# A feature-interaction tower: the leftover field pairs of layer 1 made once a tile, and two more weight chunks in f32r passes

### What is the reference?

```python
# e: (2048, 39, 16), 39 table rows for each sample; W1: (128, 39, 39), W2: (128, 128, 39)
e  = jnp.stack([tbl_0[ids[:, 0]], ..., tbl_38[ids[:, 38]]], axis=1)
x1 = relu(einsum('bhd,bmd,shm->bsd', e, e, W1) + b1)     # layer 1
x2 = relu(einsum('bhd,bmd,shm->bsd', x1, e, W2) + b2)    # layer 2
h  = concatenate([x1.sum(-1), x2.sum(-1), dense_ctx], axis=1)
h  = maximum(h @ W_top1 + b_top1, 0)
h  = maximum(h @ W_top2 + b_top2, 0)
y  = h @ W_top3
```

### What does the change do?

It splits four of the six pair chunks (2 to 5) into high and low parts instead of two (4 and 5): they are multiplied in three f32r passes instead of as one f32 matmul. All six chunks have 128 rows (chunks 4 and 5 had 117), the leftover shrinks from 36 pairs to 18, and these are made once for a whole tile, the four quarters on 32 rows each, with three row copies for every quarter. The second accumulating DMA of each slab adds four lanes (256 KB) instead of three (192 KB), so VectorE folds a slab in one operation over 640 elements instead of two, and then takes four short steps for a quarter instead of two. ScalarE, not VectorE, copies the fields of a tile, VectorE's own copy of them is gone, and the two reductions of a tile become pairs of additions. At the start the fields are copied, turned, and written to DRAM in five blocks while the gather goes on, ScalarE's queue carries half of the first quarter's spreads, and the first quarter's leftover pairs are used as f32, without copies. In the top layers some waits sit on single banks and the dense part comes behind all four first parts. The places in the quarter move for nearly all of this work.

```diff
-SPLIT = (4, 5)
+SPLIT = (2, 3, 4, 5)
 NS = len(SPLIT)
 SHIFTED = CHUNK_SHIFTS * FIELDS
 EXTRA = P - SHIFTED
-EXTRA_OTHERS = 2
-K18, K19 = SHIFTS - 2, SHIFTS - 1
...
-REST_PAIRS = 2 * sum(n for _, n in REST_FIRST)
-REST = REST_PAIRS + 1
+EXTRA_STEP = 2
+EXTRA_SHIFT = CHUNK_SHIFTS * CHUNKS
+REST_HALF = 9
+REST_PARTNER = EXTRA_SHIFT + 4
+REST_RUNS = [(0, 1, 1, REST_PARTNER, REST_HALF, 2), (REST_HALF, 1, 4, REST_PARTNER, REST_HALF, 2)]
+REST_PAIRS = 2 * REST_HALF
+REST = P // QUARTERS
...
-MORE = 3 * S2
-LEVELS = 2
-FOLDS = LEVELS * QDIMS + 3
-FIELDS_AT = (2, 3)
-TURN_AT = (2, 9)
-KEEP_AT = (3, 0)
-PAIRS_AT = {(1, 9): (2, 0), (3, 1): (2, 1), (3, 3): (2, 2), (3, 9): (2, 3),
-            (0, 1): (1, 4), (0, 3): (1, 5)}
-USE_AT = {(3, 0): (2, 0), (3, 5): (2, 1), (3, 8): (2, 2), (0, 2): (1, 3),
-          (1, 0): (1, 4), (1, 2): (1, 5), (1, 4): (1, CHUNKS)}
-HIGH_AT = {(0, 2): (1, 4), (0, 5): (1, 5)}
-LOW_AT = {(0, 6): (1, 4), (0, 9): (1, 5)}
-REST_AT = {(1, 1): (2, 0)}
-REST_HIGH_AT = {(2, 2): (2, 0)}
-REST_LOW_AT = {(2, 6): (2, 0)}
...
-FIRST_X1_AT = (2, 2)
-X1_AT = (1, 5)
-SPLIT_AT = (2, 1)
-FOLD_AT = {(0, 3): [2], (0, 6): [3], (1, 3): [4], (1, 6): [5], (2, 3): [6], (2, 6): [7, 8], (2, 9): [9],
-           (3, 1): [10], (3, 3): [0], (3, 6): [1]}
-P1_AT = (1, 9)
+MORE = 4 * S2
+FOLDED = LANES - MORE // S2 - 5
+FOLDS = QDIMS + 5
+FIELDS_AT = (2, 4)
+TURN_AT = (3, 2)
+KEEP_AT = (3, 4)
+LATER_AT = (1, 4)
+SOONER_AT = (1, 4)
+USE_ORDER = [0, 1, 2, 3, CHUNKS, 4, 5]
+PAIRS_AT = {(3, 6): (2, 0), (3, 9): (2, 1), (0, 1): (1, 2), (0, 3): (1, 3), (1, 1): (1, 4), (1, 3): (1, 5)}
+USE_AT = {(0, 0): (1, 0), (0, 4): (1, 1), (1, 4): (1, 2), (1, 6): (1, 3), (1, 8): (1, CHUNKS),
+          (2, 2): (1, 4), (2, 5): (1, 5)}
+HIGH_AT = {(0, 4): (1, 2), (0, 7): (1, 3), (1, 5): (1, 4), (1, 7): (1, 5)}
+LOW_AT = {(0, 6): (1, 2), (0, 9): (1, 3), (1, 6): (1, 4), (1, 9): (1, 5)}
+REST_AT = (1, 2, 1)
+REST_HIGH_AT = (1, 2, 5)
+REST_LOW_AT = (1, 3, 9)
...
+HEAD_ORDER = [2, 3, 4, 5, 0, 1]
+FIRST_PAIRS_AT = {(0, 3): (1, 2), (0, 6): (1, 3), (0, 9): (1, 4), (1, 1): (1, 5), (1, 3): (1, 0), (1, 6): (1, 1)}
...
+X1_AT = (2, 7)
+SPLIT_AT = (2, 9)
+FOLD_AT = {(0, 3): [1], (1, 3): [2], (2, 3): [3], (2, 6): [4, 5], (3, 1): [6, 7], (3, 3): [8, 0]}
+P1_AT = (0, 9)
...
 def chunk_runs(c):
     i, j = c % ONES, c // ONES
-    runs = [(u, CHUNK_SHIFTS, one_first(i), other_first(j, u), FIELDS) for u in range(CHUNK_SHIFTS)]
-    if j < EXTRA_OTHERS:
-        runs.append((SHIFTED, 1, one_first(i), other_first(j, CHUNK_SHIFTS), EXTRA))
-    return runs
+    runs = [(u, CHUNK_SHIFTS, one_first(i), other_first(j, u), FIELDS, 1) for u in range(CHUNK_SHIFTS)]
+    return runs + [(SHIFTED, 1, one_first(i), extra_first(j), EXTRA, EXTRA_STEP)]
...
-        def spread_rest(eng, q):
-            p, at, row = q % 2, 0, DIM * P
-            for m, n in REST_FIRST:
-                partner = (m + K18) % FIELDS
-                eng.dma_start(rest_one[at:at + 2 * n, p, :],
-                              from_dram(q, m, [row, n], [0, 2])).then_inc(rest_spread[p], 16)
-                eng.dma_start(rest_other[at:at + 2 * n, p, :],
-                              from_dram(q, partner, [row, n], [row, 2])).then_inc(rest_spread[p], 16)
-                at += 2 * n
+        def spread_rest(eng):
+            row = DIM * P
+            for q in range(QUARTERS):
+                rows_of = slice(REST * q, REST * q + REST_PAIRS)
+                eng.dma_start(rest_pairs[rows_of, :],
+                              from_dram(q, 1, [3 * row, 2], [2 * row, REST_HALF])).then_inc(rest_spread, 16)
+                eng.dma_start(rest_other[rows_of, :],
+                              from_dram(q, REST_PARTNER, [0, 2], [2 * row, REST_HALF])).then_inc(rest_spread, 16)
+        def spread_other(eng, q, j):
+            eng.dma_start(other[0:SHIFTED, q % 2, j, :],
+                          from_dram(q, other_first(j, 0), [DIM * P, FIELDS], [CHUNKS * DIM * P, CHUNK_SHIFTS])
+                          ).then_inc(other_spread[q % 2][j], 16)
+        def spread_extra(eng, q):
+            eng.dma_start(other[SHIFTED:P, q % 2, :, :],
+                          from_dram(q, extra_first(0), [EXTRA_STEP * DIM * P, EXTRA], [DIM * P, OTHERS])
+                          ).then_inc(extra_spread[q % 2], 16)
...
+            def write_first_fields():
+                for b in range(BLOCKS_T):
+                    n = min(P, FLAT - P * b)
+                    if b < BLOCKS_T - 1:
+                        sp.wait_ge(first_kept, b + 1)
+                    else:
+                        sp.wait_ge(fields_t_kept, 1)
+                    sp.dma_start(rows_out[P * b:P * b + n, :],
+                                 fields_t[0:n, b, :]).then_inc(first_out if b < BLOCKS_T - 2 else fields_out, 16)
...
+            def copy_rest(t, q, begun=False):
+                if not begun:
+                    quarter = t * QUARTERS + q
+                    sp.wait_ge(rest_low_made, t + 1)
+                    sp.sem_inc(spread_begun)
+                    sp.wait_ge(pairs_used, quarter * USES - 2 * USES + place(CHUNKS))
+                    sp.sem_inc(spread_begun)
+                of = slice(REST * q, REST * (q + 1))
+                sp.dma_start(rest_bits[0:REST, q % 2, :], rest_high_bits[of, :]).then_inc(rest_copied[q % 2], 16)
+                sp.dma_start(rest_bits[REST:2 * REST, q % 2, :], rest_high_bits[of, :]).then_inc(rest_copied[q % 2], 16)
+                sp.dma_start(rest_bits[2 * REST:REST_ROWS, q % 2, :], rest_low_bits[of, :]).then_inc(rest_copied[q % 2], 16)
+            write_first_fields()
+            sp.wait_ge(first_out, 16 * (BLOCKS_T - 2))
+            sp.wait_ge(fields_out, 16 * OUT_DMAS)
             sp.wait_ge(ones_made, 2)
-            write_fields(0, first=True)
-            for quarter in range(AHEAD):
-                if quarter == 1:
-                    sp.wait_ge(rest_copied, 32)
-                spread_fields(0, quarter, nth=quarter)
-            copy_rest(1)
+            spread_fields(0, 0, nth=0)
+            spread_rest(sp)
+            spread_fields(0, 1, nth=1)
+            sp.wait_ge(rest_low_made, 1)
+            copy_rest(0, 1, begun=True)
+            copy_rest(0, 2, begun=True)
+            spread_fields(0, 2, nth=2)
+            spread_fields(0, 3)
+            sp.wait_ge(pairs_used, 2 * USES)
+            copy_rest(0, 3, begun=True)
+            wait_spread_read(0)
+            write_fields(1)
+            load_rest(1)
+            spread_fields(1, 0)
+            spread_fields(1, 1)
+            copy_rest(1, 0)
+            copy_rest(1, 1)
+            spread_fields(1, 2)
+            copy_rest(1, 2)
...
+            def keep_first_fields_t():
+                for b in range(BLOCKS_T):
+                    n = min(P, FLAT - P * b)
+                    if b < BLOCKS_T - 1:
+                        act.wait_ge(first_turned, b + 1)
+                    else:
+                        act.wait_ge(fields_turned, 1)
+                    nc.scalar.activation(fields_t[0:n, b, :], turned[0:n, b % 2, 0:P],
+                                         ACT.Copy).then_inc(first_kept if b < BLOCKS_T - 1 else fields_t_kept, 1)
...
+            def make_rest_high(t, first=False):
+                act.wait_ge(rest_made, t + 1)
+                if not first:
+                    act.wait_ge(rest_copied[0], t * (2 * REST_COPIES) - REST_COPIES)
+                    act.wait_ge(rest_copied[1], t * (2 * REST_COPIES))
+                nc.scalar.activation(rest_high[:], rest_pairs[:], ACT.Copy).then_inc(rest_high_made, 1)
...
+            def copy_fields(t):
+                act.wait_ge(gathered, t * (16 * FIELDS))
+                act.wait_ge(fields_turned, t)
+                act.wait_ge(act_fields_copied, t * 2)
+                nc.scalar.activation(fields[:], rows[:], ACT.Copy).then_inc(fields_copied, 1)
+            def copy_act_fields(half):
+                dims = slice(DIM // 2 * half, DIM // 2 * (half + 1))
+                nc.scalar.activation(act_fields[:, :, dims], fields[:, :, dims],
+                                     ACT.Copy).then_inc(act_fields_copied, 1)
...
+            def make_rest(t):
+                dve.wait_ge(rest_spread, t * REST_LOADS + REST_LOADS)
+                nc.vector.tensor_tensor(out=rest_pairs[:], in0=rest_pairs[:], in1=rest_other[:],
                                         op=ALU.mult).then_inc(rest_made, 1)
...
-            def fold(step, t, q):
-                base = t * (FOLDS * QUARTERS) + FOLDS * q
-                if step < LEVELS * QDIMS:
-                    d, level = divmod(step, LEVELS)
-                    if level == 0:
-                        dve.wait_ge(more_added[d], t * (16 * QUARTERS) + 16 * (q + 1))
-                        dve.wait_ge(terms_added, (t * SLABS + QDIMS * q + d) * D_TERMS + D_TERMS)
-                        nc.vector.tensor_tensor(out=lanes[:, d, 4 * S2:9 * S2], in0=lanes[:, d, 4 * S2:9 * S2],
```

(171 more changed lines are left out.)

347 lines of the change are left out of this document (184 added, 163 removed).

### Where does the old version spend its time?

The page is one execution under the profiler, slowest core; times in us unless marked ns, Lnnn a source line. Parts: engine busy times, 40 slices in busy tenths (PEclk is TensorE's granted clock), DMA queues, the critical chain, the costliest instruction groups (busy, mean ns, idle before and its releaser), DMA issues.

```text
span 2265.5 us, 44635 instructions
## 1 busy us (share of the span) xinstructions
PE 2154.2 (95%) x8960; PEld 1659.8 (73%) x8960; DVE 1991.5 (88%) x5416; ACT 1841.1 (81%) x6513; POOL 1275.5 (56%) x1198
## 2 busy tenths in 40 slices
PE   0599999999999999999999999999999999999999
PEld 0377777777777777777777777777777777777766
DVE  1479999999999999999999999999999999998982
ACT  1378888888888888888888888888888888888874
POOL 7756465665647465565647556474656647474220
PEclk9999999999999999999999999999999999999989
DMA  3678888888878888888888888888888888888670
GB/s 92 132 148 178 169 174 181 180 167 183 178 163 175 180 181 164 180 179 168 178 183 179 169 172 179 181 172 172 183 178 175 167 184 180 167 179 177 117 127 1
DMA packets 173187, 373.27 MB, mean 165 GB/s; under 512 B 31381, under 2 KB 89881, under 8 KB 172809
## 3 DMA queue, kind: packets, MB, share of 16 engines
q0 software_dynamic: 94944, 257.16, 63.1%
q1 hardware_dynamic: 77554, 113.90, 16.4%
q10 hardware_dynamic: 488, 0.44, 0.1%
HBM read 102.31 MB, written 7.35 MB: 48 GB/s over the span
## 4 chain that ended last, share of the span: by engine, by line
PE 69%; DMA 12%; DVE 8%; SPq 5%; issue 4%; POOL 2%; ACT 1%; DVEq 1%; ACTq 0%; POOLq 0%
PE parts L1073 18%; PE parts L1075 18%; PE parts L1074 18%; DMA rest<-rest_low 7%; PE x_sum L1038 7%; DMA spread_from<-fields_t 3%; DVE lanes L946 3%; POOL rows L497 2%; PE x_sum L1030 1%; SPq L431 1%; PE x_sum L1031 1%; PE x_sum L1032 1%; DVE pairs L773 1%; PE parts L1104 1%; PE x_sum L1022 1%
## 5 line engine op out<-in xcount | busy, mean ns | idle before, releaser
L1073 PE MATMUL parts<-w_high,x_high 128*128 128x512 f32 (+1 forms) x2560 | 1095.8, 428 | 10.8 <-DVE lanes L946 7.4
L946 DVE SCALAR_TENSOR_TENSOR lanes<-parts,dve_fields,lanes 128x128 f32<-128x128 f32 x3328 | 953.0, 344 | 118.5 <-PE parts L1075 118.3
L674 ACT ACTIVATE lanes<-parts,act_fields 128x128 f32<-128x128 f32 x3072 | 882.9, 396 | 210.3 <-PE parts L1075 180.7
L1075 PE MATMUL parts<-w_high,x_low 128*128 128x512 f32 (+1 forms) x2560 | 990.2, 387 | 0.0
L1074 PE MATMUL parts<-w_low,x_high 128*128 128x512 f32 (+1 forms) x2560 | 987.9, 386 | 0.0
L674 ACT ACTIVATE scaled<-parts,act_fields 128x128 f32<-128x128 f32 x3072 | 851.2, 409 | 69.5 <-PE parts L1075 65.5
L497 POOL DMA_INDIRECT rows<-tbl,idx x663 | 787.9, 1188 | 203.1 <-issue 201.8
L1073 PEld LDWEIGHTS parts<-w_high,x_high 128*128 128x128 f32 x2560 | 481.9, 188 | 166.7 <-issue 53.8
L1074 PEld LDWEIGHTS parts<-w_low,x_high 128*128 128x128 f32 x2560 | 482.3, 188 | 145.1 <-issue 60.4
L525 POOL DMA_DIRECT2D lanes<-scaled x256 | 246.7, 964 | 553.2 <-ACT scaled L674 493.4
L1075 PEld LDWEIGHTS parts<-w_high,x_low 128*128 128x128 f32 x2560 | 480.9, 188 | 97.5
(11 more groups left out here) (111 smaller groups left out, 897.1 us busy)
## 6 DMA issues: line engine op xcount, KB each, us to landing
lanes<-scaled POOLq DMA_DIRECT2D x256, 768.0 KB, 9.4
lanes<-lanes POOLq DMA_DIRECT2D x256, 192.0 KB, 8.7
other<-spread_from SPq DMA_DIRECT2D x192, 234.0 KB
one<-spread_from SPq DMA_DIRECT2D x128, 234.0 KB
rows<-tbl,idx POOLq DMA_INDIRECT x663
rest<-rest SPq DMA_DIRECT2D x63, 74.0 KB
rest<-rest_low SPq DMA_DIRECT2D x63, 74.0 KB
spread_from<-fields_t SPq DMA_DIRECT2D x16, 256.0 KB, 6.3
```

The lines of the kernel that those rows point to most:

```text
L674: last_one = nc.scalar.activation(into, parts[:, g % BANKS, S2 * j:S2 * (j + 1)], ACT.Copy, scale=act_fields[:, m, i:i + 1])
L946: nc.vector.scalar_tensor_tensor(out=into, in0=part, scalar=scale, in1=into if made else b2_rows[:], op0=ALU.mult, op1=ALU.add).then_inc(t ...
L1073: nc.tensor.matmul(into, high, w2_high[:, w], start=True, stop=False)
L1075: nc.tensor.matmul(into, low, w2_high[:, w], start=False, stop=True).then_inc(parts_made, 1)
```

### How fast was the old version?

| | before |
|---|---|
| median of 3 runs | 2265.17 us (2263.17 to 2271.43) |
| profiled execution, its own time | 2267.31 us |
| its span | 2265.5 us |
| PE busy | 2154.2 us (95%) |
| DVE busy | 1991.5 us (88%) |
| ACT busy | 1841.1 us (81%) |
| POOL busy | 1275.5 us (56%) |
| DMA queue q0 (POOL's) | 257.16 MB, 63.1% of 16 engines |
| DMA queue q1 | 113.90 MB, 16.4% |

### Faster or slower?

New time over old: 1.0233, so slower.

The changed kernel takes 2319.94 us (2318.87 to 2325.21) against 2268.3 us for the kernel before in the same session, a ratio of 1.0233 (95% interval 1.0203 to 1.0263). It is 88 us above the 2232 us forecast, and close to the 2310 us that the prediction named as the strongest way to the other side.

A forecast was written before the change was run, and what follows sets the result against it. TensorE was taken to bound the kernel through its 64 quarters (PE busy 95%). Sum: 2265 - 22 (own work) - 8 - 8 (head) - 1 (end) + 5 (waits) = 2231, rounded to 2232 us; range 2210 to 2256 us.

The forecast's parts named there:

- strongest way to the other side: VectorE's last-slab crowding, not absorbed by five banks, costs PE 83 us, giving 2310 us; slower by over 0.5%: 0.07.
- VectorE against TensorE: Per quarter VectorE about 0.8 us less, ScalarE about 1 us more, neither takes over; last-slab waits 5 us in all.
- TensorE's own work: Two pair chunks in each of 64 quarters become three f32r passes, 0.17 us less each: 22 us less.
- The head: First quarter without leftover row copies, 8 us less; successor of a late-landing copy issued earlier, 8 us less.
- The end: The end of the kernel gives perhaps 1 us less.
- The larger DMA: The larger accumulating DMA adds bytes to a queue at 63% and stays off the path; no time counted.

### Why was the prediction wrong?

**The main cause.** The change moved TensorE's work on pair chunks out of the last slab of every quarter, while VectorE kept about 4 us of other work there (fold steps, the relu, products) between its terms, the operations that scale and add a bank's results and so free the bank. TensorE ran ahead of it (6.7 us of own work in that slab instead of 9.3), met banks that VectorE had not yet drained, and at the start of the next quarter waited for the product of chunk 0, made at the end of that crowded stretch. A steady quarter went from 32.66 to 33.68 us. With only the places moved at which TensorE uses these chunks, so that none is in the last slab, and nothing else of the change, the kernel before took 2320.62 us instead of 2266.04: 55 us more. In the changed kernel, with chunk 0 put back into the last slab and its product made ahead of the crowd, the time fell from 2319.94 to 2267.97 us. That these two times equal those of the changed kernel and of the kernel before is chance, as the own work of the engines differs between them.

**VectorE against TensorE: this step failed.** The prediction compared the engines by the quarter (VectorE about 0.8 us less, ScalarE 1 us more, "neither takes over on average"), saw that the last slab had six inserted operations of VectorE and no pair chunk, and sized the waits that come of it at 5 us in all. They cost about 75 us: the 55 steady quarters grew by 56.6 us although 55 x 0.34 = 19 us of TensorE's work were gone from them. The average was right (VectorE's busy time fell by 36.9 us, 0.6 us for a quarter, to 84% of the span) and did not decide, because TensorE stops as soon as the bank it used five groups ago is not drained. The prediction did name this crowd as its strongest way to the other side, at 1.3 us in each quarter and 2310 us, but took the five banks to absorb it; measured were 1.4 us in each quarter. What it did not see is the second place: TensorE uses chunk 0 behind the first group of a quarter, straight behind its product. That wait was the larger one: the first slab of a quarter takes 1.3 us above its own work (0.1 before), the last one 0.9 us (0.4 before).

**The crowd and the nearness.** With chunk 0 used two groups later the changed kernel took 2289.63 us, 30 us less, and the waits for banks rose from 25.0 to 50.0 us: the product was near its use, but VectorE was late for the banks too. With the four short steps of the fold in each quarter cut to one column, about 2 us less work for VectorE, it took 2254.49 us, 65 us less, and the waits for banks fell to 3.2 us. With both it took 2237.36 us, 83 us less and not 95, so the two overlap. Not shown is how much of VectorE's lag comes from the low part of x1 and the copy of the sum, 1.3 us that moved to the end of the third slab: they were not moved alone.

**TensorE's own work: right.** The forecast was 0.17 us less for each of 128 chunks, 22 us. With two of the four split chunks of each quarter back as f32 matmuls the changed kernel took 2344.86 us, 25 us more. The Trainium skill ("FP8 and Floating Point Precision", TensorE Precision Notes) counts four passes through the array for true FP32. By that the ratio to three f32r passes would be 4 to 3, an estimate that takes all passes as equally long; the trace has 0.86 to 0.69 us, 3.7 passes at the pace of 0.23 us, so it agrees nearly.

**The head: more came than forecast, but it was given back.** Forecast were 8 us for the first quarter and 8 us for a row copy of the leftover that had landed late; the first slab ended 9.8 us earlier, and the three behind it took 13.2 us less, where the kernel before had stood 9.40 us for that copy. Not foreseen were the 15.7 us lost in the next four quarters. Two slabs hold nearly all of them: in one ScalarE, which now copies the next tile's fields, stands 7.31 us for that tile's gather and TensorE 6.38 us for ScalarE; in the other ScalarE stands 3.99 us for an accumulating DMA. The prediction gave ScalarE's copy no wait.

**The end.** What follows the last slab took 6.4 us less, not 1. In the kernel before TensorE stood 1.24 and 1.13 us between 2190 and 2196 us, and behind that its granted clock was 0.50, the lower level of 1.2 GHz, with passes 0.43 us apart; the changed kernel ran the same passes 0.23 us apart, at 1.00, 2.4 GHz. As an estimate, some 20 passes at 0.20 us and the two waits are 6.4 us. That the waits brought the clock down was not tried.

**The larger DMA.** The second accumulating transfer of a slab, now 256 KB, had a median of 7.6 us to landing against 8.7 before, and VectorE waited 0.2 us for it in the steady part, against 4.2 before: off the path, as said. It was not tried alone. With VectorE relieved of the short steps it came to 18.6 us of waits.

The Trainium skill ("Perfetto Trace Analysis", Per-instruction lifecycle) says that the profiler estimates the end of a matmul and does not observe it. By that, time lost by PE is to be taken from starts; the trace agrees: before the use of chunk 0 there are 1.45 us between two starts where 0.23 is the pace, 1.22 us lost, beside an idle time of 1.06 us.

### What carries over to other kernels?

When engines run in fixed orders and are coupled by a few buffers, compare them stretch by stretch and not only by totals: for each stretch add up what each engine has to do, and keep the lag between them within what the buffers hold. Moving work of the bounding engine is not neutral, since it also hides the other engine's crowd; move the other engine's work with it. And put a product further ahead of its use than the worst lag of the engine that makes it.

### What did the runs show that was not expected?

- One line of places in the kernel before costs 2.4% (2266.04 to 2320.62 us), with no work added.
- VectorE relieved of about 2 us of work in a quarter gave 65 us instead of 128 us: it then stood 36.7 us for two DMAs for which it had stood 0.2 us in the same stretch of the changed kernel, the leftover's loads and the second accumulating DMA.
- A wait costs more than its idle time in the profile: 0.23 + 0.60 would be 0.83 us between starts, and 1.00 us was measured. The profile gives the pass before the wait 0.40 us, though the next could start 0.23 us behind it, and 0.40 + 0.60 is 1.00.
